# Graph attention layer: the pipeline's opening and closing written out in orders of their own

### What does this kernel compute?

```
normed  = layernorm(x) * g1 + b1
q, k, v = normed @ Wq + bq, normed @ Wk + bk, normed @ Wv + bv       (8 heads)
logits  = q @ k.T / sqrt(32) + (2 * adj - 1)
w       = softmax(logits) * (0.25 + 0.75 * adj)
w       = w / max(sum(w), 1e-6)
hidden  = x + (w @ v) @ Wo + bo
h2      = layernorm(hidden) * g2 + b2
out     = hidden + gelu(h2 @ Wf1 + bf1) @ Wf2 + bf2
```

### Which lines change?

Every engine gets a function `opening()` and a function `closing()` in which the pieces stand one by one in an order chosen for these ends, each with constant units, waits and banks. The guards (`live`, `first`, `past`) are gone. The opening now takes the place of iterations 0 to 9 and the closing that of 16 to 22; iterations 10 to 15 are the loop, whose order and banks are the old ones. Waits that another wait implies are left out of it. The small instruction `tick` of VectorE becomes a reciprocal. All the rest of the functions that issue pieces is the same. The diff, cut:

```diff
-    LEAD = 7
-    assert N == P and T == 512 and UNITS >= LEAD + 5 and FC == 8 and U == 4
+    FROM, UPTO = 10, 16
+    assert N == P and T == 512 and UNITS == 16 and FC == 8 and U == 4
...
-        def steady(engine, iteration):
-
-            for i in range(LEAD + 1):
-                iteration(i)
-            with engine.Fori(LEAD + 1, UNITS - 2) as i:
-                iteration(i)
-            for i in range(UNITS - 2, UNITS + LEAD):
-                iteration(i)
...
         def _(act):
+            def opening():
+                act.wait_ge(gains_set, 1)
+                weight_hi(0, w_qkvo["q"][0], raw[:, 0, :, :], gain_q)
+                act.wait_ge(offset_ready[0], 1)
+                normalise(0, 0, 0)
+                normalise(0, 0, 1)
+                act.wait_ge(norm_T[0], 1)
+                norm_hi(0, 0, 0, flex[0])
+                weight_hi(1, w_qkvo["k"][0], raw[:, 1, :, :], gain_kv)
...
         def _(pe):
+            def opening():
+                shift_in_biases()
+                pe.wait_ge(normed[0], 2)
+                norm_transposes(0, 0, 0, flex[0])
+                norm_transposes(0, 0, 1, flex[2])
+                pe.wait_ge(norm_T_lo[0], 2)
+                qk_piece(0, 0, flex[1])
+                qk_piece(0, 1, flex[2])
+                qk_piece(0, 2, flex[0])
+                pe.wait_ge(qk_lo, 1)
+                qk_piece(0, 3, flex[1])
+                pe.wait_ge(qk_lo, 2)
+                pe.wait_ge(adj_loaded, 16)
+                adj_transposes(0, flex[2])
+                pe.wait_ge(qk_hi, 4)
+                rough_logits(0, 0)
+                pe.wait_ge(qk_lo, 3)
+                val_piece(0, 0, flex[0])
+                pe.wait_ge(shift_ready, 1)
+                shift_transposes(0, 0)
+                pe.wait_ge(qk_lo, 4)
+                pe.wait_ge(shift_rows_ready, 1)
+                logits(0, 0)
...
+                pe.wait_ge(att_ready, 4)
+                att_transposes(0, 1, flex[1])
+                val_piece(2, 0, flex[2])
+                pe.wait_ge(resid_done, 1)
+                qk_piece(2, 0, flex[0])
+                pe.wait_ge(att_T_lo, 2)
+                project(0, 1, flex[1])
+                pe.wait_ge(shift_ready, 4)
+                shift_transposes(1, 1)
+                pe.wait_ge(shift_rows_ready, 4)
+                logits(1, 1)
+                pe.wait_ge(resid_done, 2)
+                qk_piece(2, 1, flex[1])
+                pe.wait_ge(p_lo_ready, 5)
+                mix_values(1, 0)
+                pe.wait_ge(val_sum, 5)
+                qk_piece(2, 2, flex[2])
+                pe.wait_ge(qk_lo, 10)
+                qk_piece(2, 3, flex[1])
+                pe.wait_ge(normed[1], 2)
+                norm_transposes(1, 0, 0, flex[0])
+                pe.wait_ge(qk_lo, 11)
+                norm_transposes(1, 0, 1, flex[2])
+                pe.wait_ge(qk_hi, 12)
+                rough_logits(2, 0)
+                pe.wait_ge(p_lo_ready, 6)
+                mix_values(1, 1)
+                pe.wait_ge(norm_T_lo[1], 2)
+                ff1_piece(0, 0, flex[2])
+                ff1_piece(0, 1, flex[0])
...
+            def closing():
...
+                pe.wait_ge(gelu_done, 125)
+                ff1_piece(15, 7, flex[2])
+                pe.wait_ge(gelu_done, 126)
+                pe.wait_ge(h_lo_pool, 124)
+                ff2_piece(15, 0, 0, flex[1])
+                pe.wait_ge(h_lo_pool, 128)
+                ff2_piece(15, 0, 1, flex[1])
...
+            opening()
+            with pe.Fori(FROM, UPTO) as i:
+                iteration(i)
+            closing()
...
             def tick():
-                dve.tensor_tensor(tick_out[:, :], quarter[:, :], quarter[:, :], ALU.add)
+                dve.reciprocal(tick_out[:, :], quarter[:, :])
...
+            def opening():
+                dve.wait_ge(x_loaded, 16)
+                stats(0, 0, 0)
+                stats(0, 0, 1)
+                gains()
+                dve.wait_ge(stats_done[0], 2)
+                aggregate(0, 0)
+                dve.wait_ge(moments[0], 1)
+                dve.wait_ge(x_loaded, 32)
+                stats(0, 1, 0)
+                dve.wait_ge(w_hi_made, 1)
+                weight_lo(0, *w_qkvo["q"], raw[:, 0, :, :], gain_q)
+                stats(0, 1, 1)
+                dve.wait_ge(stats_done[0], 4)
+                dve.wait_ge(offset_ready[0], 1)
+                aggregate(0, 1)
+                dve.wait_ge(norm_T_hi[0], 1)
+                norm_lo(0, 0, 0, flex[0])
+                dve.wait_ge(w_hi_made, 2)
+                weight_lo(1, *w_qkvo["k"], raw[:, 1, :, :], gain_kv)
+                dve.wait_ge(norm_T_hi[0], 2)
+                norm_lo(0, 0, 1, flex[2])
...
+                stats(0, 3, 0)
+                stats(0, 3, 1)
...
+                maximum(0, 0)
+                qk_lo_part(0, 3, flex[1])
+                weight_lo(3, *w_qkvo["o"], raw[:, 3, :, :], WS)
+                dve.wait_ge(val, 1)
+                val_biased(0, 0, flex[0])
+                dve.wait_ge(logit_done, 1)
+                add_adjacency(0, 0)
+                add_adjacency(0, 1)
...
+                add_adjacency(1, 3)
+                dve.wait_ge(recip_ready, 5)
+                attended(1, 0)
+                dve.wait_ge(qk_hi, 11)
+                qk_lo_part(2, 2, flex[2])
+                weight_lo(4, wf1_hi, wf1_lo, raw_f1, gain_f1)
+                dve.wait_ge(norm_T_hi[1], 1)
+                norm_lo(1, 0, 0, flex[0])
```

More of the change, by code:

```diff
@@ L231, in _ @@
             sp.dma_start(raw_f2, Wf2.rearrange("(c p) n -> p c n", p=P)).then_inc(w_loaded[5], 16)
-            def iteration(i):
[L234 to L247, removed]
@@ L249, in _ @@
-            steady(sp, iteration)
+            def opening():
+                sp.wait_ge(x_loaded, 16)
+                sp.wait_ge(x_loaded, 32)
+                sp.wait_ge(x_loaded, 48)
+                load_x(3)
+                sp.wait_ge(adj_T, 1)
+                load_adj(1)
+                load_x(4)
+                sp.wait_ge(adj_T, 2)
+                load_adj(2)
+                sp.wait_ge(x_loaded, 80)
+                load_x(5)
+                sp.wait_ge(x_loaded, 96)
+                load_x(6)
+                sp.wait_ge(adj_T, 3)
+                load_adj(3)
+                sp.wait_ge(out_ready, 1)
+                store(0, 0)
+                sp.wait_ge(out_ready, 2)
+                store(0, 1)
+                sp.wait_ge(out_ready, 3)
+                store(1, 0)
+                load_x(7)
+                sp.wait_ge(out_ready, 4)
+                store(1, 1)
+                load_adj(4)
+                sp.wait_ge(x_loaded, 128)
+                load_x(8)
+                sp.wait_ge(adj_T, 5)
+                load_adj(5)
+                sp.wait_ge(out_ready, 5)
+                store(2, 0)
+                sp.wait_ge(out_ready, 6)
+                store(2, 1)
+                sp.wait_ge(adj_T, 6)
+                load_adj(6)
+                sp.wait_ge(x_loaded, 144)
+                load_x(9)
+                sp.wait_ge(out_ready, 7)
+                store(3, 0)
@@ new lines, in iteration @@
+            def iteration(i):
+                sp.wait_ge(out_ready, i * 2 - 12)
+                store(i - 7, 1)
+                sp.wait_ge(adj_T, i - 3)
+                load_adj(i - 3)
+                sp.wait_ge(x_loaded, i * 16)
+                load_x(i)
+                sp.wait_ge(out_ready, i * 2 - 11)
+                store(i - 6, 0)
+            def closing():
+                sp.wait_ge(out_ready, 20)
+                store(9, 1)
+                sp.wait_ge(adj_T, 13)
+                load_adj(13)
+                sp.wait_ge(out_ready, 21)
+                store(10, 0)
+                sp.wait_ge(out_ready, 22)
+                store(10, 1)
+                sp.wait_ge(adj_T, 14)
+                load_adj(14)
+                sp.wait_ge(out_ready, 23)
+                store(11, 0)
+                sp.wait_ge(out_ready, 24)
+                store(11, 1)
+                sp.wait_ge(adj_T, 15)
+                load_adj(15)
+                sp.wait_ge(out_ready, 25)
+                store(12, 0)
+                sp.wait_ge(out_ready, 26)
+                store(12, 1)
+                sp.wait_ge(out_ready, 27)
+                store(13, 0)
+                sp.wait_ge(out_ready, 28)
+                store(13, 1)
+                sp.wait_ge(out_ready, 29)
+                store(14, 0)
+                sp.wait_ge(out_ready, 30)
+                store(14, 1)
+                sp.wait_ge(out_ready, 31)
+                store(15, 0)
+                sp.wait_ge(out_ready, 32)
+                store(15, 1)
@@ L250, in _ @@
+            opening()
+            with sp.Fori(FROM, UPTO) as i:
+                iteration(i)
+            closing()
             sp.wait_ge(stored, 16 * (B // 2))
@@ L341, in _ @@
-            steady(pool, iteration)
+            def opening():
+                pool.wait_ge(moments[0], 1)
+                inv_std(0, 0)
```

(274 more changed lines are left out.)

3201 lines of the change are left out of this document (2694 added, 507 removed).

### Where does the old version spend its time?

One profiled execution on the slowest core, in us unless ns is written; L12 is line 12 of the kernel. 1 busy time (PEld: TensorE's weight loads), 2 busy tenths in 40 slices (PEclk: granted clock), 3 DMA queues, 4 the chain that ended last, 5 costly groups with the idle time before them and its releaser, 6 DMA issues.

```text
span 710.1 us, 20514 instructions
## 1 busy us (share of the span) xinstructions
PE 676.6 (95%) x8596; PEld 486.2 (68%) x8596; DVE 516.9 (73%) x939; ACT 527.1 (74%) x845; POOL 461.9 (65%) x393
## 2 busy tenths in 40 slices
PE   4688799999999999999999999999999999999996
PEld 3366568686776868676776867677686767768665
DVE  4698977787777778777777878677787777778410
ACT  3576795978779597877959688786969778687662
POOL 2154797676758667675867767686876757476841
PEclk9988999999999999999999999999999999999999
DMA  8311010010101010010101001010000000000000
GB/s 228 115 38 47 1 47 31 26 36 17 47 30 44 30 41 18 15 44 30 44 30 44 15 16 47 31 47 31 17 20 15 29 17 17 31 2 32 1 30 31
DMA packets 31165, 25.41 MB, mean 36 GB/s; under 512 B 3840, under 2 KB 30848, under 8 KB 31104
## 3 DMA queue, kind: packets, MB, share of 16 engines
q1 hardware_dynamic: 30016, 23.48, 10.6%
q10 hardware_dynamic: 1088, 1.05, 0.4%
HBM read 16.13 MB, written 8.39 MB: 35 GB/s over the span
## 4 chain that ended last, share of the span: by engine, by line
PE 90%; DVE 5%; DMA 1%; ACT 1%; SPq 1%; issue 1%; POOL 0%; POOLq 0%; DVEq 0%
PE flex L564 46%; PE flex L690 23%; PE mixed L564 5%; PE flex L591 4%; PE logit L642 3%; PE flex L664 2%; PE mixed L657 2%; PE logit L634 2%; DVE shift L950 1%; DMA hid<-in_x 1%; PE logit L622 1%; PE flex L596 1%; DVE p L960 1%; DVE e L955 1%; PE mixed L552 0%
## 5 line engine op out<-in xcount | busy, mean ns | idle before, releaser
L286 POOL TENSOR_TENSOR p_lo<-p,p_hi 128x1024 f16<-128x1024 f32 x64 | 140.2, 2192 | 102.5 <-ACT p_hi L393 102.5
L289 POOL TENSOR_TENSOR h_lo<-h,h_hi 128x512 f16<-128x512 f32 x128 | 146.1, 1162 | 30.5 <-ACT h_hi L403 29.9
L690 PE MATMUL flex<-wf_hi,h_hi 128*128 128x256 f16 x512 | 139.7, 273 | 3.5 <-POOL h_lo L289 2.8
L690 PE MATMUL flex<-wf_hi,h_lo 128*128 128x256 f16 x512 | 139.6, 273 | 0.0
L690 PE MATMUL flex<-wf_lo,h_hi 128*128 128x256 f16 x512 | 139.5, 273 | 0.0
L955 DVE TENSOR_TENSOR e<-logit,adjT 128x1024 f32<-128x1024 f32 x64 | 76.6, 1219 | 41.6 <-PE logit L642 41.6
L564 PE MATMUL flex<-nT_hi,wf_hi 128*128 128x512 f16 x256 | 97.1, 379 | 0.0
L564 PE MATMUL flex<-nT_hi,wf_lo 128*128 128x512 f16 x256 | 97.0, 379 | 0.0
L564 PE MATMUL flex<-nT_lo,wf_hi 128*128 128x512 f16 x256 | 97.0, 379 | 0.0
L399 ACT ACTIVATE h<-flex,bias_folded 128x512 f32<-128x512 f32 x128 | 87.2, 681 | 7.6 <-PE flex L564 7.5
L950 DVE TENSOR_REDUCE shift<-logit 128x16 bf16<-128x2048 f32 x32 | 73.2, 2287 | 14.1 <-PE logit L622 14.0
(11 more groups left out here) (123 smaller groups left out, 1711.7 us busy)
## 6 DMA issues: line engine op xcount, KB each, us to landing
hid<-in_x SPq DMA_DIRECT2D x16, 512.0 KB, 4.6
out<-hid SPq DMA_DIRECT2D x32, 256.0 KB, 2.2
adj_sb<-in_adj SPq DMA_DIRECT2D x16, 256.0 KB, 3.0
h_hi<-in_L_gnn_Wf SPq DMA_DIRECT2D x1, 1024.0 KB, 6.5
h_lo<-in_L_gnn_Wf SPq DMA_DIRECT2D x1, 1024.0 KB, 9.0
h<-in_L_gnn_Wq ACTq DMA_DIRECT2D x1, 256.0 KB, 4.4
h<-in_L_gnn_Wk ACTq DMA_DIRECT2D x1, 256.0 KB, 5.5
h<-in_L_gnn_Wv ACTq DMA_DIRECT2D x1, 256.0 KB, 5.9
```

The source lines that it names most:

```text
L286: pool.tensor_tensor(p_lo[s][:, :], p32[s][:, :], p_hi[s][:, :], ALU.subtract).then_inc(p_lo_ready, 1)
L289: pool.tensor_tensor(h_lo[:, f, :], h32[:, f % 4, :], h_hi[:, f, :], ALU.subtract).then_inc(h_lo_pool, 1)
L690: mm = pe.matmul(dst[:, jj * D:(jj + 1) * D], lhs, rhs, start=(f == 0 and n == 0), stop=(f == FC - 1 and n == 2))
```

### How fast was the old version?

| | |
|---|---|
| median of 3 runs | 712.2 us |
| the profiled execution's own time, and its span | 711.93 us, 710.1 us |
| mean granted TensorE clock | 0.988 |
| TensorE matmul busy | 676.6 us (95%) |
| ScalarE busy | 527.1 us (74%) |
| VectorE busy | 516.9 us (73%) |
| GpSimd busy | 461.9 us (65%) |

### What was predicted before the run?

TensorE was taken to bound the middle, with VectorE busiest in the opening, where TensorE idles. From 712.2 us, 4.5 of idle, 2.5 of clock and 1 at the end gave 704.2; predicted 704.5 us, range 698 to 711 us.

### Did it help?

The edit saved 1.1% of the run time.

The kernel after takes 704.19 us (703.87 to 706.05, 4 runs) against 712.22 us before (4 runs); the ratio is 0.9894, 95% interval 0.9873 to 0.9914. That is 8.0 us less. The profiled execution spans 702.4 us, 7.7 us less than before.

What follows compares the result with a forecast made beforehand.

Steps and rivals of the forecast that it cites:

- The sum: Whole kernel: 712.2 - 4.5 - 2.5 - 1 = 704.2 us, from less idle time, a clock that falls less, and the end.
- The idle time at the opening (4.5 us): TensorE between 20 and 80 us: of 13.3 us idle, 4 to 5 us would go; VectorE's load keeps most.
- the first projection would start later: Opening: VectorE's first two weight parts precede the normalised low parts; in the other side's case it slips by 1.5 us.
- The clock (2.5 us): Opening: the granted clock, averaging 0.79 in the last 40 us to 80 us, would fall less, giving 2 to 3 us.
- The place of the first feed-forward weight's low part: VectorE at the opening: it moves from ahead of unit 0's adjacency sums to after unit 1's; no size of its own.
- The loop was taken to be unchanged (0 us): Middle of the run, where TensorE sets the time: the loop is unchanged, so only the two ends can move the time.
- The end (1 us): Last down projection: its first quarter waits for gelu 126 and low part 124, not all gelus; 1 us gained.
- the change removes no arithmetic: Whole diff: no arithmetic is removed; work is placed in another order at the two ends; no size given.

### Why the forecast time was right and most of its parts were not

**The main cause.** The gain of 8.0 us (712.22 to 704.19 us) has three sources, put in one by one. The new loop alone took the kernel to 711.07 us; the new opening took off another 3.8 us (707.31 us); the new closing, on the loop alone, 2.0 us (709.1 us), with 2.8 us less in the last stretch of its profiled run. These add up to 7.0 of the 8.0 us, within the spread of the runs. The closing is worth more than its median says, since half of its runs had a lower granted clock: at equal clock it spans 3.6 us less than the loop alone. The cause at the closing is shown: ScalarE's table loads (below). In the opening, TensorE's order and banks put pieces of other units into the waits for VectorE's maxima: these waits fell from 8.9 to 1.7 us. About 5 us came back as longer waits for normalised low parts (2.6 to 5.7 us) and for the low parts of attention (0.3 to 2.3 us). With less idle time, TensorE was also granted the full clock for longer. That it is this order is argued from the waits; no run took TensorE's order alone, since the banks tie all engines together.

**The sum.** The forecast was 4.5 us of idle and 2.5 us of clock at the opening, and 1 us at the end: 704.2 us. The total came out. By the profiles the parts are 3 to 4 us at the opening, 1 to 2 us in the middle and 3 us at the end, in place of 7, 0 and 1, so the match is in good part luck: errors that cancel.

**The idle time at the opening (4.5 us).** Right in kind, too large. TensorE's idle time in the first 130 us fell by 2.5 us, from 26.0 to 23.5: between 20 and 80 us from 13.3 to 11.0 us, in the first 20 us from 12.2 to 10.2, and 1.5 us of new idle time came after 100 us. VectorE's load does hold the gain down: it is busy 19.65 and 18.66 of 20 us in two stretches of the new opening. Some 2.2 us of each are not work, but instructions that lasted longer beside GpSimd's (the last section has them). The forecast feared that the first projection would start later; it starts at 17.40 in place of 19.68 us, since the transposes ahead of it start at 12.63 in place of 15.80 us.

**The clock (2.5 us).** Right in kind; the size is open. The mean granted clock is 0.988 in both profiles, and the stretches read as if the loss had only moved: 0.79 from 40 to 80 us before, against 0.93 from 20 to 80 us, 0.85 from 80 to 100 us and 0.95 in the first 20 us after. But the clock records begin at 24.2 us before and at 14.5 us after, and the time ahead of them prints as 1.00. The first projection's matmuls come 415 ns apart before the change, where the same shape takes 216 ns at full clock, so TensorE was at the low level (1.2 of 2.4 GHz) up to 24.2 us. With this counted, it was busy at the low level for 26.5 us before and 22.6 us after. An estimate from the matmuls' distances puts the gain at 0.8 us in this pair of profiles and at 1.6 us between the profiles of loop and opening and of the loop alone. Over all runs, the recorded clock averages 0.985 with the old opening (73 runs) and 0.990 with the new (16 runs), which is an estimated 2.4 us, as the kernel before spans 713.3 us at 0.981 and 709.6 us at 0.988. The Trainium skill, "TensorE: Matmul & The Clock Gate", section "Part 1: The HAM clock gate", says that the throttled state is the default and that activity releases it. The trace agrees in this: the run starts at the low level, every later low stretch but the one at the very end lies in the first 100 us, where TensorE still idles, and none in the busy middle.

**The place of the first feed-forward weight's low part.** First among the changes at the opening, the forecast named that VectorE makes this part after unit 1's adjacency sums and no longer ahead of unit 0's. That move is a harm. Moved alone in the kernel before to its new place, it made that kernel 4.9 us slower (717.96 us): in the old place 2.3 of its 2.46 us lay in time in which VectorE would have waited for TensorE, and in the new place it delays the first feed-forward piece by all of it, after which the clock also fell. Moved back alone in the kernel after, the wait before that piece fell from 2.88 to 0.35 us and the time from 704.19 to 703.08 us, the latter within the spread. In the new place its two instructions take 4.64 us in place of 2.46, as the second is held up beside a GpSimd instruction. A busy engine was taken for a limiting one: at 33 us VectorE was full and yet had slack.

VectorE's timeline in the kernel after shows that piece, and the wait behind it:

```profile
74.92 4.64 DVE L2733 SCALAR_TENSOR_TENSOR wf_lo<-h_hi,gain_f,wf_hi 128x1024 f16<-128x1024 f32 x2
79.49 1.28 DVE L2774 TENSOR_TENSOR nT_lo<-flex,nT_hi 128x512 f16<-128x512 f32 x2
```

```profile
80.82 0.61 PE L1729 MATMUL flex<-nT_hi,wf_hi 128*128 128x512 f16 x1 [2.88 <-DVE nT_lo L2774]
```

**The loop was taken to be unchanged (0 us).** This step failed. The order and banks are the old ones, but implied waits are gone and a small VectorE instruction is a reciprocal, and an iteration went from about 41.1 to 40.92 us. With that alone the kernel took 711.07 us in place of 712.29. Iterations outside the loop took 40.90 us before, so most of the cost was in the loop's own form, its waits with computed numbers; that is argued from these distances.

**The end (1 us).** Too small, and the wrong mechanism. The forecast gave it to the last down projection's earlier start. With that start put back in the kernel after, the time stayed within the spread (704.93 us, ratio to before 0.9889 against 0.9894), and the last 84 matmuls began at 689.67 us against 689.71 us, since they wait for the last low part in any case. The gain is on ScalarE. The kernel before loaded the exponential table after each unit's last gelu, also after units 14 and 15, where no exponential follows; the load of 1.28 us stood between the last gelu and the last high part, and TensorE waited. With these two loads left out of the kernel before, it took 709.27 us in place of 712.29, and in its profiled run 2.6 of the 2.8 us that the new closing saves after 650 us were gone (each counted as TensorE's time beyond the same matmuls at their pace in the middle). The forecast noted that the change removes no arithmetic, which is true, but a table load is not arithmetic: the kernel before calls `table_of(ACT.Exp)` in every iteration that has a gelu, and the new closing has no call once unit 14's gelus have begun. The Trainium skill, "ScalarE: Activation LUTs", section "What ACT_TABLE_LOAD costs", gives 1283 ns for the load, and the trace agrees (1.28 us); it adds about 1380 ns of drain, which this trace does not show: the load starts 0.02 us after the gelu's end, and the next instruction 0.01 to 0.02 us after the load's.

### What carries over to other kernels?

When a pipeline is drained or filled with the loop's own code, look for what it still does for units that do not exist, above all on the chain of the last unit: here a table load. A busy engine is not a limiting one: before moving a piece of its work, ask what the next piece would wait for, since a piece in that slack is free and the same piece ahead of another engine's start is not. When several terms are forecast for one change, test them one by one, as a right total does not confirm them. And check a clock column of 1.00 at the start of a run against the pace of the matmuls: where the trace has no record yet, it says nothing. Compare the clocks of all runs, since one pair of profiles can hide a difference that the runs show.

### What was not expected of the hardware?

The same VectorE instructions took very different times with GpSimd at work. The two of the first feed-forward weight took 1271 ns each before, 1706 ns moved alone, 2360 ns after; one on 128x256 elements took 286 ns before and 2447 ns after. The groups of VectorE's instructions in the first 100 us (busy us, mean ns of one), before and then after:

```profile
L896 DVE SCALAR_TENSOR_TENSOR wf_lo<-h_hi,gain_f,wf_hi 128x1024 f16<-128x1024 f32 x2 | 2.5, 1271 | 0.0
L914 DVE TENSOR_SCALAR bv_row<-bv_row 128x256 f32<-128x256 f32 x1 | 0.3, 286 | 0.0
```

```profile
L2733 DVE SCALAR_TENSOR_TENSOR wf_lo<-h_hi,gain_f,wf_hi 128x1024 f16<-128x1024 f32 x2 | 4.6, 2360 | 0.0
L2751 DVE TENSOR_SCALAR bv_row<-bv_row 128x256 f32<-128x256 f32 x1 | 2.4, 2447 | 0.0
```

GpSimd's timeline in the kernel after has its addition of a bias row over the same times:

```profile
17.45 4.65 POOL L323 TENSOR_TENSOR hid<-hid,bo_row 128x1024 f32<-128x1024 f32 x2
...
75.14 3.34 POOL L323 TENSOR_TENSOR hid<-hid,bo_row 128x1024 f32<-128x1024 f32 x1
```

The instruction of 2447 ns ran from 19.8 to 22.2 us and ended with the second of GpSimd's two additions (17.45 to 22.1 us). The Trainium skill, "SBUF — State Buffer", section "Who interferes with whom", says that VectorE's instructions with two SBUF inputs, and `tensor_scalar` in its two-port modes, share a port pair with GpSimd, that this pair is an exclusive lock, and for the two-port modes that whoever issues first has it for the whole instruction. These rows agree with a wait of that kind, and so do the four places that the two weight instructions had in these kernels. Before, both started with GpSimd idle and took 1266 and 1276 ns; GpSimd's addition, which started during the second, took 2.79 us in place of 2.35. In each other kernel one of the two started well inside a GpSimd instruction, took 2139 to 3382 ns and ended 1.1 us after it, as at 79.56 us in the kernel after, where GpSimd had ended at 78.48 us. No run here moved GpSimd's instruction to show it.
